# Two feed forwards whose first layer norm moves into the attention before them, and a last attention with its vector work reordered

### What does this kernel compute?

```python
def xattn_0(x, ctx):                     # 16 heads of 64
    h = ln(x, g1, be1); x = attn(h, h, Wq1, Wk1, Wv1, Wo1, bo1) + x
    h = ln(x, g2, be2); x = attn(h, ctx, Wq2, Wk2, Wv2, Wo2, bo2) + x
    h = ln(x, g3, be3); a, gate = split(h @ Wp + bp)
    return a * gelu(gate) @ W2 + b2 + x
def mamba_stack(x, ctx):                 # 4 layers of a scan over 64 + 512 tokens
    p = silu(ctx @ pre_w1) @ pre_w2      # 64 tokens put ahead of each sequence
    h = concat([p, x])
    for l in range(4): h = h + mamba_block(rmsnorm(h, norm_w[l]), ...)
    return rmsnorm(h, final_norm_w)[:, 64:]
def xattn_2(x, ctx):                     # 16 heads of 16
    x = x + attn(ln(x, ln1), ln(ctx, ln2)) @ Wproj + bproj
    return x + gelu(ln(x, ln3_w, ln3_b) @ W1 + b1) @ W2 + b2
def xattn_3(x, ctx):                     # one head of 256
    qn, kvn = ln(x), ln(ctx)
    probs = softmax((qn @ Wq.T + bq) @ (kvn @ Wk.T + bk).T)
    return x + probs @ (kvn @ Wv.T + bv) @ Wd.T + bd
```

### What was edited?

Three edits. Both cross attentions run a ninth norm (b = 8, which reads batch 8 % 8 = 0 of X, after its residual sum) with the gain and bias of the feed forward's norm; their tables of turns on the two one-bank lanes gain a mean and a variance. The feed forwards drop the norm of batch 0 at their start; two matmuls of two columns and six one-column copies raise the semaphores that the rest of the stage counts on. In the last attention VectorE's order changes.

```diff
@@ cross_attention_0 (cross_attention_2 alike, with b + 2 <= B, l3w and l3b)
-    x_in = lambda b: [(P, core.X[:, k, b, PRE:S1]) for k in range(KD)]
+    x_in = lambda b: [(P, core.X[:, k, b % B, PRE:S1]) for k in range(KD)]
...
-                if b + 1 < B and t == 1:
+                if t == 1:
                     scale(b + 1)
...
-                if b + 1 < B and t == 0:
+                if b < B and t == 0:
                     mean(b + 1)
-                if b + 1 < B and t == 1:
+                if b < B and t == 1:
                     variance(b + 1)
...
-                if b + 1 < B and t == 0:
+                if b < B and t == 0:
                     centre(b + 1)
...
-                    last = e.activation(own, own, ACT.Identity, scale=core.v("g2", k), bias=core.v("be2", k))
+                    last = e.activation(own, own, ACT.Identity, scale=core.v("g2" if b < B else "g3", k), bias=core.v("be2" if b < B else "be3", k))
...
@@ feed_forward, TensorE
-            norm_mean_pe(e, core, ln, V, x_in(0), core.mean_d, T)
+            e.matmul(core.lane_v[:, 0:2], core.ident[:], core.ident[:, 0:2], start=True, stop=True).then_inc(ln.v_full, 1)
+            e.matmul(core.lane_s[:, 0:2], core.ident[:], core.ident[:, 0:2], start=True, stop=True).then_inc(ln.s_full, 1)
             if pre:
                 pre.project(e)
-            norm_variance_pe(e, core, nm, ln, S, 0, x_in(0), core.mean_d, squared, T)
@@ feed_forward, VectorE
-            norm_centre_dve(e, core, ln, V, x_in(0), centred, T)
+            e.wait_ge(ln.v_full, 1)
+            e.tensor_copy(opened[:, 0:1], core.lane_v[:, 0:1]).then_inc(ln.v_free, 1)
+            e.tensor_copy(opened[:, 1:2], core.one[:, 0:1]).then_inc(nm.scaled, 1)
             if pre:
                 pre.keep(e)
-            S.add()
-            norm_scale_dve(e, core, nm, ln, S(), rows, centred, std, normed, norm[0])
@@ feed_forward, ScalarE
             e.preload_act_table_set("natural_log_exp_and_others")
-            norm_act(e, core, nm, ln, V, S, 0, rows, centred, squared, std, normed, norm[1], T)
+            e.activation(opened[:, 2:3], core.one[:, 0:1], ACT.Copy).then_inc(nm.squared, 1)
+            e.activation(opened[:, 3:4], core.one[:, 0:1], ACT.Copy).then_inc(nm.rstd, 1)
+            e.activation(opened[:, 4:5], core.one[:, 0:1], ACT.Copy).then_inc(nm.ready, 1)
+            e.wait_ge(ln.s_full, 1)
+            e.activation(opened[:, 5:6], core.lane_s[:, 0:1], ACT.Copy).then_inc(ln.s_free, 1)
@@ last_attention, VectorE
             centre(0)
             centre(1)
+            shift(0)
+            centre(2)
+            centre(3)
             for p in range(pairs):
-                shift(p)
+                normalise(p)
                 if p + 1 < pairs:
-                    centre(2 * p + 2)
-                    centre(2 * p + 3)
-                normalise(p)
+                    shift(p + 1)
                 residual(p)
+                if p + 2 < pairs:
+                    centre(2 * p + 4)
+                    centre(2 * p + 5)
```

More of the change, by code:

```diff
@@ L662, in cross_attention_0 @@
     in_turn = lambda events: {event: i for i, event in enumerate(events)}
-    V = in_turn([("mean", 0)] + [(what, b + d) for b in range(B + 1) for what, d in (("mean", 1), ("out0", -1)) if 0 <= b + d < B])
-    S = in_turn([("var", 0)] + [(what, b + d) for b in range(B + 1) for what, d in (("var", 1), ("out1", -1)) if 0 <= b + d < B])
+    V = in_turn([("mean", 0)] + [(what, b + d) for b in range(B + 1) for what, d in (("mean", 1), ("out0", -1)) if 0 <= b + d < B + (d > 0)])
+    S = in_turn([("var", 0)] + [(what, b + d) for b in range(B + 1) for what, d in (("var", 1), ("out1", -1)) if 0 <= b + d < B + (d > 0)])
     def v_lane_free(e, event):
@@ L762, in mean @@
                 for k in range(KD):
-                    mm = e.matmul(lane_v, core.mean_d[:], core.X[:, k, b, PRE:S1], start=(k == 0), stop=(k == KD - 1))
+                    mm = e.matmul(lane_v, core.mean_d[:], core.X[:, k, b % B, PRE:S1], start=(k == 0), stop=(k == KD - 1))
                 mm.then_inc(ln.v_full, 1)
@@ L956, in _ @@
                     e.activation(probs[:, t, :], probs[:, t, :], ACT.Exp).then_inc(exp_done, 1)
-                if b + 1 < B and t == 0:
+                if b < B and t == 0:
                     square(b + 1)
-                if b + 1 < B and t == 1:
+                if b < B and t == 1:
                     root(b + 1)
-                if b + 1 < B and t == 2:
+                if b < B and t == 2:
                     affine(b + 1)
@@ L979, in feed_forward @@
     gate, at = core.area(at, 2, T)
+    opened, at = core.area(at, 6)
     ln, nm = Lanes(core, name), Norm(core, name)
@@ L1281, in cross_attention_2 @@
         (what, b + d) for b in range(B + 2) for what, d in (("out1", -2), ("mean", 2), ("mix", -1), ("query", 1), ("out0", -1))
-        if 0 <= b + d < B and (what, b + d) not in (("mean", 0), ("query", 0), ("mean", 1), ("out1", B - 1))])
+        if 0 <= b + d < B + (what == "mean") and (what, b + d) not in (("mean", 0), ("query", 0), ("mean", 1), ("out1", B - 1))])
     S = in_turn([("var", 0), ("query", 0)] + [
-        (what, b + d) for b in range(B + 1) for what, d in (("var", 1), ("mix", -1), ("query", 1)) if 0 <= b + d < B and (what, b + d) != ("var", 0)] + [("out1", B - 1)])
+        (what, b + d) for b in range(B + 1) for what, d in (("var", 1), ("mix", -1), ("query", 1)) if 0 <= b + d < B + (what == "var") and (what, b + d) != ("var", 0)] + [("out1", B - 1)])
     def v_lane_free(e, event):
@@ L1329, in _ @@
                 b, t = divmod(n, QT)
-                if b + 1 < B and t == 0:
+                if t == 0:
                     scale(b + 1)
@@ L1413, in _ @@
                 if t == 0:
-                    if b + 1 < B:
+                    if b < B:
                         variance(b + 1)
@@ L1417, in _ @@
                         project_out(b - 2, 1)
-                if b + 2 < B and t == 1:
+                if b + 2 <= B and t == 1:
                     mean(b + 2)
@@ L1490, in affine @@
                 for k in range(KD):
-                    last = e.activation(normed[:, k, :], normed[:, k, :], ACT.Identity, scale=core.v("l1w", k), bias=core.v("l1b", k))
+                    last = e.activation(normed[:, k, :], normed[:, k, :], ACT.Identity, scale=core.v("l1w" if b < B else "l3w", k), bias=core.v("l1b" if b < B else "l3b", k))
                 last.then_inc(nm.ready, 1)
@@ L1527, in _ @@
                         .then_inc(t_free, 1)
-                if b + 1 < B and t == 1:
+                if b < B and t == 1:
                     affine(b + 1)
-                if b + 2 < B and t == 2:
+                if b + 2 <= B and t == 2:
                     square(b + 2)
```

### What did one profiled run look like?

One profiled execution on the slowest core, in us unless ns is written; L12 is line 12 of the kernel. 1 busy time (PEld: TensorE's weight loads), 2 busy tenths in 40 slices (PEclk: granted clock), 3 DMA queues, 4 the chain that ended last, 5 costly groups with the idle time before them and its releaser, 6 DMA issues. The chain is left out here.

```text
span 6854.6 us, 73694 instructions
## 1 busy us (share of the span) xinstructions
PE 6140.2 (90%) x20586; PEld 2577.3 (38%) x20586; DVE 5100.9 (74%) x5938; ACT 3774.8 (55%) x6915; POOL 4645.0 (68%) x2164
## 2 busy tenths in 40 slices
PE   9999999999998888888888888888888888888898
PEld 4555555544443332323332323333323333323444
DVE  4444444543218999999999999999999999995623
ACT  4444444432226666666666666666666666664532
POOL 3333334223008999999999999999999999993300
PEclk9999999999999999999999999999999999999998
DMA  2000000213003232333232333232333232332000
GB/s 78 0 0 0 0 0 0 83 25 118 0 0 90 63 87 63 87 79 90 63 87 63 87 79 91 63 87 63 87 79 89 63 87 63 86 79 56 5 0 25
DMA packets 228700, 387.51 MB, mean 57 GB/s; under 512 B 46304, under 2 KB 64416, under 8 KB 225936
## 3 DMA queue, kind: packets, MB, share of 16 engines
q1 hardware_dynamic: 228368, 383.75, 23.0%
HBM read 207.14 MB, written 23.40 MB: 34 GB/s over the span
## 5 line engine op out<-in xcount | busy, mean ns | idle before, releaser
L2580 POOL TENSOR_TENSOR work<-work,weights 128x1024 f32<-128x1024 f32 x1152 | 2693.3, 2366 | 14.0 <-PE banks L2444 7.4
L2444 PE MATMUL banks<-work 128*64 128x512 f32 x4608 | 1359.2, 671 | 554.0 <-POOL work L2585 553.7
L2500 DVE TENSOR_TENSOR_SCAN banks<-banks,work 128x512 f32<-128x512 f32 x1368 | 1710.0, 1271 | 41.6 <-ACT banks L2548 41.3
L2548 ACT ACTIVATE banks<-work 128x512 f32<-128x512 f32 x2304 | 1501.1, 680 | 68.6 <-DVE work L2292 43.1
L2500 DVE TENSOR_TENSOR_SCAN work<-banks,work 128x512 f32<-128x512 f32 x936 | 1173.7, 1270 | 98.3 <-ACT banks L2548 70.9
L2585 POOL TENSOR_TENSOR work<-work,weights 128x1024 f32<-128x1024 f32 x468 | 1104.8, 2361 | 160.4 <-ACT work L2167 160.4
L2005 PE MATMUL banks<-work,weights 128*128 128x512 f32 (+31 forms) x3796 | 1147.3, 453 | 3.6 <-DVE work L2265 3.0
L606 POOL TENSOR_TENSOR work<-work 128x1024 f32<-128x1024 f32 x256 | 480.0, 1895 | 778.8 <-DVE work L472 778.4
L2298 DVE TENSOR_TENSOR work<-banks,weights 128x512 f32<-128x512 f32 x1368 | 902.4, 670 | 0.0
L2005 PEld LDWEIGHTS banks<-work,weights 128*128 128x128 f32 x3796 | 636.5, 190 | 605.1 <-issue 526.5
L2444 PEld LDWEIGHTS banks<-work 128*64 128x64 f32 x4608 | 269.1, 144 | 1414.7 <-POOL work L2585 853.8
(11 more groups left out here) (320 smaller groups left out, 7300.2 us busy)
## 6 DMA issues: line engine op xcount, KB each, us to landing
weights<-mamba_bc SPq DMA_DIRECT2D x592, 256.0 KB, 5.0
work<-work SPq DMA_DIRECT2D x1160, 128.0 KB, 2.3
weights<-mamba_taps SPq DMA_DIRECT2D x5, 2048.0 KB, 7.4
weights<-cross_vo SPq DMA_DIRECT2D x16, 512.0 KB, 6.9
mamba_taps<-work SPq DMA_DIRECT2D x4, 2048.0 KB, 6.8
cross_vo<-weights SPq DMA_DIRECT2D x6, 1024.0 KB, 8.9
work<-in_conv_rows SPq DMA_DIRECT2D x16, 256.0 KB, 5.8
out_T<-X SPq DMA_DIRECT2D x8, 512.0 KB, 3.3
```

The costliest lines, as they stand in the source:

```text
L2444: mm = e.matmul(ybank[k % 2][64 * h:64 * h + 64, :], fold, ring_pair(n, j)[:, h, :], start=False, stop=(a == SP_ - 1))
L2500: e.tensor_tensor_scan(ub if by_pool(j) else da, da, ub, state[:, i:i + 1], ALU.mult, ALU.add).then_inc(scanned, 1)
L2548: e.activation(banks[:, slot_of(i), :], dt_rep[:, k % 2, h, :], ACT.Exp, scale=decay[:, f:f + 1]).then_inc(da_full, 1)
L2580: e.tensor_tensor(ring_pair(n, j), u_rep[:, k % 2], bc[:, a, 0, :].unsqueeze(1).to_broadcast([P, 2, TC]), ALU.mult) \
```

### How long did it take before?

| what | before |
|---|---|
| median of 3 runs | 6849.94 us (6849.8 to 6850.25) |
| profiled execution | 6856.39 us, its span 6854.6 us |
| granted TensorE clock, mean | 0.947 |
| busy in the span | PE 90%, DVE 74%, ACT 55%, POOL 68% |
| cross attention 0, 1450 to 1550 us | PE 97.69 us of 100, DVE 45.83, ACT 32.40, POOL 26.54 |
| cross attention 2, 6350 to 6450 us | PE 95.97 us of 100, DVE 74.21, ACT 54.30, POOL 39.69 |
| last attention, 6770 to 6850 us | PE 65.47 us of 80, DVE 38.06, ACT 16.27, POOL 11.24, clock 0.70 |

### What happened to the run time?

Run time stayed within half a per cent, down by 0.46%.

The changed kernel takes 6822.24 us (median of 5 runs, 6818.73 to 6826.85) against 6850.25 us before (5 runs, 6849.8 to 6860.37): a ratio of 0.9954, 95% interval 0.9943 to 0.9966, 28 us less. The prediction was 24 us less. Its profiled execution took 6822.24 us, its span 6820.4 us. The profiled execution of before lies high among its runs (6856.39 us), so the two traces lie 34 us apart and not 28.

A forecast was written before the change was run, and what follows sets the result against it. One block per stage, so a shorter stage shortens the total; TensorE bounds the cross attentions. Feed forward norms net 8.0 and 8.4 us, last attention 7.8 us: 24.2 us less, so 6826 us, range 6818 to 6835.

The forecast's parts named there:

- The openings: Start of feed forwards 0 and 2: with the norm already made, the first real matmul starts earlier, 9.9 and 10.3 us gone.
- The price in the cross attentions: Cross attentions, TensorE busy 96 to 98%: the added mean and variance, eight records of 0.43 us, cost 3.4 us each, twice.
- strongest way to the other side: Cross attentions: ninth norm stalls ScalarE's and GpSimd's in-order queues in each last batch; some 16 us each, time 6851 us.
- The clock at the start of the feed forwards: First matmuls of feed forwards 0 and 2: slow after TensorE idled; a shorter idle gives back 1.5 us per stage.
- The last attention: Four softmax steps move under transpose, copy and output matmuls: 2.7 us three times plus 0.6 gone, 0.9 given back: 7.8 us.

### Why was the prediction nearly right, and where it missed?

**The main cause.** The change took 28 us off (6850.25 to 6822.24 us), and it has two parts of nearly equal size. Making the first norm of both feed forwards inside the attentions, alone, gave 16.4 us; the new VectorE order in the last attention, alone, gave 13.6 us. The first part comes from the openings of the two feed forwards, where TensorE mostly waited: between the attention's last residual sum and the first W1 matmul there were 20.7 and 13.4 us in the kernel before, and there are 11.1 and 2.8 us in the changed one.

**The openings** were forecast 9.9 and 10.3 us shorter. On average over the traces with each form (four with the norm at the start of the feed forward, two without) they fell from 20.9 to 11.1 us and from 13.05 to 2.8 us: 9.8 and 10.3 us. Reading where the last wait of the opening would end, at the kept projection and at the table load, was enough. The Trainium skill (ScalarE: Activation LUTs, What ACT_TABLE_LOAD costs) gives a load about 1283 ns, and 1380 ns more for a drain. The trace agrees with the first (1.28 us) and not with the second: the small copies follow the load at once (the load runs 6493.94 to 6495.22, the first copy starts at 6495.24), and the load ahead of the first norm in feed forward 0 of the kernel before starts at 1647.73, 0.01 us after the instruction ahead of it ended.

**The price in the cross attentions** was taken as 3.4 us each, the full TensorE time of a mean and a variance, because TensorE is busy 96 to 98% there. That step failed: on average over three traces with and three without, the stages grew by 1.1 and 1.7 us (1.1 to 1.7 and 2.1 to 2.4 us between traces of the same granted clock), and a kernel that has the ninth norms and keeps the feed forwards' own is only 2.1 us longer (between 6 us less and 7 us more). The busy share was read in the middle of the stage. The ninth norm runs in the last batch or two, where work for a next batch is missing, and there TensorE waits up to 1.7 us at a time for GpSimd's scaled probabilities. The stage's idle time on TensorE is 1.5 and 1.1 us shorter with the ninth norm. The prediction's strongest way to the other side, that the ninth norm would hold up ScalarE's and GpSimd's queues and cost 16 us in each cross attention, did not come about.

**The clock at the start of the feed forwards** was to give 1.5 us in each. In feed forward 0 it gave more: the first 16 records took 7.13 us in both traces with the short opening, and 8.89 to 9.88 us, 9.3 us on average, in the four with the long one. In feed forward 2 it gave nothing: in the changed kernel the first eight took 6.78 us instead of 5.24, granted clock 0.53 instead of 0.75, although TensorE had idled only 1.1 us just before them. That varies: with the norms alone they took 5.29 us behind the same 1.1 us, and with the long opening 5.2 us three times and 6.5 us once, so on average 0.5 us were lost. The two terms together, 2.2 - 0.5 = 1.7 us, are less than the 3 us forecast, and this miss leans the other way from that in the price.

**The last attention** was forecast 7.8 us shorter and came out 13.6 us shorter. The mechanism was right as far as it went: the four softmax steps moved under the transposes and the output matmuls. It was to remove 2.7 us three times and 0.6 us more, and to give back 0.9 us. In the kernel with the new order alone the distance from the output matmuls to the next scores is 3.5 us instead of 5.6, twice, since now the means fill it, and the last wait ahead of the transposes is 3.05 us instead of 6.61: 2.0 + 2.0 + 3.6 = 7.6 us. So the sum of 7.8 us for the waits was nearly met, though its parts were not: 2.0 us twice where 2.7 stood. The term that was missing is the granted clock in this stage. It was in the table of before (0.70), and the sum took every matmul's time as given. Before, TensorE idled 1.86 us ahead of the scores of each late pair (the third and the fourth), and those scores took 6.2 us, the variances behind them 3.5. With the new order alone there is no idle time there, and they take 3.7 and 1.9 us. From the scores' start to the start of the output matmuls a late pair takes 6.6 us instead of 11.1 to 11.2, 9.1 us less for the two; with the 7.6 us these are 16.7 of the 17.1 us by which the stage is shorter in the trace. That this is the clock and no contention shows the old order with the last mean of two pairs made twice: more TensorE work, the same VectorE, ScalarE and GpSimd work, and the scores take 3.76 us, in a stretch at a granted clock of 1.00 instead of 0.55; the kernel got 6.3 us shorter (ratio 0.999, interval 0.998 to 1.0), its last attention 10.2 us shorter in the trace. The slow variances of before ran at a granted clock of 0.50 while the other three engines were idle. The Trainium skill (TensorE: Matmul & The Clock Gate, What's actually happening) says that "the default state is throttled, and activity releases the throttle"; the runs agree in part: four matmul records more in each late pair, in place of the idle time, and the clock stayed at 1.00, but the variances of before kept TensorE busy for all of 3.30 us and ran at 0.50.

So the forecast of 24 us against 28 measured owes part of its closeness to luck. Three terms were off and did not all lean one way: 4 us too much for the ninth norms (3 us between traces of the same clock), 1.3 us too much hoped of the clock in the feed forwards, and nothing reckoned for the clock in the last attention, which was worth some 6 us by the medians (13.6 measured less 7.6 from the waits) and 9 us in the traces. With these three terms put right by the averages the sum is 24.2 + 4.0 - 1.3 + 6 = 33 us. The 28 us measured have an interval from 23 to 39 us, and against the 28 later executions of the kernel before (median 6853.8 us) the changed kernel is 31.6 us shorter, so what is left over lies within the spread of the runs.

**What stays open.** How much of the last attention's gain is clock varies from one execution to the next: three traces of the old order had stages of 79.3, 79.3 and 73.4 us, two of the new order 63.5 and 62.2. Averaged over the traces the differences add up to 33 us (18.9 for the norms, 14.5 for the last attention), the medians to 28; the runs of the changed kernel alone spread over 8 us. And what decides when the clock falls is not shown, as the last section tells.

### What carries over to other kernels?

A pipeline's prologue that stands alone at the start of a stage can be made as one more turn of the pipeline before it, and its price is read from the last batches of that pipeline, where the next batch's work is missing, not from the busy share in the middle. Where the granted clock of a stretch is well under 1, an idle gap of TensorE can cost its own length and again what the matmuls behind it lose; look at both. Such a gap can be closed by order, or, to test it cheaply, by harmless repeated matmuls, as here.

### What did the runs show of the hardware that was not expected?

In the last attention the clock went with short gaps. Ahead of the scores of a late pair TensorE idled 1.86 us five times, over the traces of the old order, and each time the 32 score records ran near half clock (5.96 to 6.26 us). Behind gaps of 0.82 us or less they ran at full clock (3.68 to 3.76 us), seven times out of seven. But the gap alone does not decide it. In cross attention 2 of the changed kernel a gap of 1.82 us, with more gaps of over a microsecond behind it, went with a granted clock of 1.00:

```profile
6470.97 1.07 PE L1372 MATMUL banks<-work 128*32 128x512 f32 x8 [1.82 <-ACT work L1531]
```

And means ran slowly with no gap ahead of them. In the kernel before, those of the second pair took 6.50 us right behind the first pair's variances; in the changed kernel, those right behind the output matmuls took 4.93 us in one pair and 3.70 us in the next:

```profile
6779.31 6.50 PE L1601 MATMUL banks<-X,mean_d 128*128 128x512 f32 x8
```

```profile
6775.87 4.93 PE L1606 MATMUL banks<-X,mean_d 128*128 128x512 f32 x8
...
6792.06 3.70 PE L1606 MATMUL banks<-X,mean_d 128*128 128x512 f32 x8
```

The same kinds of work stood ahead of both of the last two, so these rows do not tell what made the difference.

VectorE's scaling of the first norm took 3.60 us in feed forward 0 and 1.42 us in feed forward 2; in the first GpSimd was at work beside it, in the second it was idle:

```profile
1655.60 3.60 DVE L191 SCALAR_TENSOR_TENSOR work<-work,vec 128x512 f32<-128x512 f32 x2 [3.40 <-ACT work L208]
...
6512.79 1.42 DVE L191 SCALAR_TENSOR_TENSOR work<-work,vec 128x512 f32<-128x512 f32 x2 [6.02 <-ACT work L208]
```

Both are of the kernel before. The Trainium skill (SBUF — State Buffer, SBUF: two separate sides) has VectorE instructions with two inputs in SBUF, the on-chip memory, and GpSimd instructions that read SBUF take turns at one pair of ports; the two durations (3.60 and 1.42 us) agree with it, but no run here changed GpSimd's work alone, so this is argued and not shown.
